# Edge-count keys moved behind the second attention layer's node work, and a store wait taken from VectorE

### What does this kernel compute?

```python
def _gat_conv(x, src, dst, num_nodes, W, a_s, a_d, heads, out_ch):
    h = (x @ W).reshape(-1, heads, out_ch)
    alpha_s = (h * a_s[None]).sum(-1)
    alpha_d = (h * a_d[None]).sum(-1)
    e = alpha_s[src] + alpha_d[dst]
    e = jnp.where(e > 0, e, NEG_SLOPE * e)
    m = jax.ops.segment_max(e, dst, num_segments=num_nodes)
    w = jnp.exp(e - m[dst])
    denom = jax.ops.segment_sum(w, dst, num_segments=num_nodes)
    alpha = w / (denom[dst] + 1e-16)
    out = jax.ops.segment_sum(alpha[:, :, None] * h[src], dst, num_segments=num_nodes)
    return out
...
    x = jax.nn.elu(x)
    x = _gat_conv(x, src, dst, N, W2, a_src2, a_dst2, 1, HIDDEN_DIM)
    x = x[:, 0, :] + b2
    norm = jnp.maximum(jnp.linalg.norm(x, axis=1, keepdims=True), 1e-12)
    return x / norm
...
x = _layernorm(x + _L0_gnn_ref(edge_index, x, ...))      # passes gat1, gat2
x = _layernorm(x + _L1_gnn_ref(x, edge_index, ...))      # passes tc1, tc2
x = _layernorm(x + _L2_gnn_ref(src, dst, x, ...))        # pass pt
x = _layernorm(x + _L3_gnn_ref(x, edge_index), axis=-1)  # gc1, gc2
```

### What was edited?

The keys keep their operations. On VectorE, TensorE and ScalarE they come after the node work of `gat2` (on TensorE and ScalarE also after the tables of `tc1`) instead of before it. GpSimd waits for them ahead of the gathers of `tc1`, which overwrite the edge lists in `rows`; TensorE and VectorE wait until the tiles and PSUM banks of the keys are free again. VectorE, at the end of the network's tail in `gat1` and `gat2`, waits for the last GELU and no longer for the stores of its result. SyncE's wait for these stores, which stood ahead of `pt`, stands ahead of `tc1`.

```diff
--- before.py
+++ after.py
@@ -389,8 +389,7 @@
         def mlp_tail_dve(dve, kind):
             for m in [G - 1] + LATE:
                 mlp_scale(dve, kind, 0, m)
-            for q in range(U):
-                dve.wait_ge(sem(f"mlp_stored{q}"), 16 * (MG // U) * (order(kind) + 1))
+            dve.wait_ge(sem("mlp_gelus"), G * (order(kind) + 1))
 
 
 
@@ -559,6 +558,8 @@
 
         def pass_pool(pool, kind):
             pool.wait_ge(sem("tables_written"), 16 * P * (order(kind) + 1))
+            if kind == "tc1":
+                pool.wait_ge(sem("keys_made"), KTILES)
 
             def step(it, c, first, last):
                 s = c % U
@@ -1556,7 +1557,7 @@
                 if kind in GC:
                     counts_sp(sp, kind)
                     continue
-                if kind == "pt":
+                if kind == "tc1":
                     for q in range(U):
                         sp.wait_ge(sem(f"mlp_stored{q}"), 16 * (G // U))
                 pass_sp(sp, kind)
@@ -1590,12 +1591,13 @@
             windows_pe(pe)
             for kind in KINDS:
                 (pass_pe if kind in SOFT else counts_pe)(pe, kind)
-                if kind == "gat2":
-                    keys_pe(pe)
                 for q in range(P):
                     post_pe(pe, kind, q)
                     if after(kind) in SOFT:
                         tables_pe(pe, after(kind), q)
+                if kind == "gat2":
+                    keys_pe(pe)
+                    pe.wait_ge(sem("keys_kept"), KTILES)
 
         @block.vector
         def _(dve):
@@ -1604,10 +1606,11 @@
             for kind in KINDS:
                 if kind in SOFT:
                     pass_dve(dve, kind)
+                for q in range(P):
+                    post_dve(dve, kind, q)
                 if kind == "gat2":
                     keys_dve(dve)
-                for q in range(P):
-                    post_dve(dve, kind, q)
+                    dve.wait_ge(sem("keys_turned"), KTILES)
 
         @block.scalar
         def _(act):
@@ -1616,12 +1619,12 @@
                 tables_act(act, KINDS[0], q)
             for kind in KINDS:
                 (pass_act if kind in SOFT else counts_act)(act, kind)
-                if kind == "gat2":
-                    keys_act(act)
                 for q in range(P):
                     post_act(act, kind, q)
                     if after(kind) in SOFT:
                         tables_act(act, after(kind), q)
+                if kind == "gat2":
+                    keys_act(act)
 
 
 WEIGHTS = (["L0_gnn_" + w for w in ("a_src1", "a_dst1", "b1", "a_src2", "a_dst2", "b2")]
```

### What did one profiled run look like?

One profiled execution on the slowest core, in us unless ns is written; L12 is line 12 of the kernel. 1 busy time (PEld: TensorE's weight loads), 2 busy tenths in 40 slices (PEclk: granted clock), 3 DMA queues, 4 the chain that ended last, 5 costly groups with the idle time before them and its releaser, 6 DMA issues. The chain is left out here.

```text
span 6295.2 us, 96272 instructions
## 1 busy us (share of the span) xinstructions
PE 4495.7 (71%) x20660; PEld 2925.5 (46%) x20660; DVE 4915.9 (78%) x8350; ACT 2747.7 (44%) x4598; POOL 4175.7 (66%) x4380
## 2 busy tenths in 40 slices
PE   2677777647777763688888758888884777777497
PEld 1455555325555542345455434544543455555265
DVE  5788888658888885699999859999993999999601
ACT  1577777637777773233333323333331333333200
POOL 3777777557777773677777577777774777777400
PEclk9778888768888895798998869899995888888699
DMA  6666666446666661577777557777772777777576
GB/s 227 147 170 167 172 173 168 125 91 167 168 173 167 171 171 55 134 188 180 186 185 179 154 119 182 182 186 184 185 177 48 198 196 200 196 198 197 139 260 214
DMA packets 1543470, 1066.91 MB, mean 169 GB/s; under 512 B 746802, under 2 KB 1360184, under 8 KB 1543344
## 3 DMA queue, kind: packets, MB, share of 16 engines
q1 hardware_dynamic: 1061660, 592.99, 34.5%
q0 software_dynamic: 140192, 282.81, 20.0%
q10 hardware_dynamic: 341492, 189.66, 10.2%
HBM read 686.65 MB, written 463.12 MB: 183 GB/s over the span
## 5 line engine op out<-in xcount | busy, mean ns | idle before, releaser
L572 POOL DMA_INDIRECT rows<-table,ix x4080 | 3885.7, 952 | 1250.1 <-issue 1216.4
L598 PEld LDWEIGHTS ps<-cst,rows 128*128 128x128 f32 x4896 | 755.4, 227 | 495.2 <-issue 495.2
L833 ACT ACTIVATE rows<-ps 128x512 f32<-128x512 f32 x1020 | 607.2, 595 | 851.3 <-PE ps L650 820.0
L816 ACT ACTIVATE arg<-dl 128x512 f32<-128x512 f32 x510 | 319.4, 626 | 1472.6 <-DVE dl L764 1423.7
L722 DVE TENSOR_TENSOR_SCAN ex<-fl,ex,ps 128x512 f32<-128x512 bf16 x510 | 647.7, 1270 | 387.4 <-PE ps L607 386.7
L598 PE MATMUL ps<-cst,rows 128*128 128x128 f32 x4896 | 834.1, 322 | 0.0
L757 DVE TENSOR_TENSOR_SCAN Nx<-ps,Nx,fl 128x512 f32<-128x512 f32 x510 | 648.4, 1271 | 0.0
L797 DVE TENSOR_TENSOR_SCAN num<-ps,num,pv 128x512 f32<-128x512 f32 x510 | 647.7, 1270 | 0.0
L791 DVE TENSOR_TENSOR_SCAN den<-ps,den,wt 128x512 f32<-128x512 f32 x510 | 639.4, 1254 | 0.0
L596 PE MATMUL ps<-cst,rows 128*128 128x128 f32 x1632 | 317.5, 354 | 428.7 <-DMA rows<-table,ix 427.0
L650 PE MATMUL ps<-cst,num 128*128 128x128 f32 x2040 | 558.6, 289 | 0.0
(11 more groups left out here) (266 smaller groups left out, 7758.4 us busy)
## 6 DMA issues: line engine op xcount, KB each, us to landing
ends<-rows ACTq DMA_DIRECT2D x612, 256.0 KB
fl<-flags SPq DMA_DIRECT2D x1020, 128.0 KB
xd<-spread SPq DMA_DIRECT2D x1020, 128.0 KB
counts<-M SPq DMA_DIRECT2D x610, 200.0 KB
ends<-rows SPq DMA_DIRECT2D x408, 256.0 KB
rows<-table,ix POOLq DMA_INDIRECT x4080
TT<-counts SPq DMA_DIRECT2D x12, 3200.0 KB, 11.0
rows<-counts SPq DMA_DIRECT2D x12, 3200.0 KB, 11.2
```

What stands on the lines that cost most here:

```text
L572: pool.indirect_dma_start(out=Gt[s][:, j, h, :], out_offset=None, in_=table[:, :], in_offset=on_axis0(ix[s][:, k:k + 1])) \
L598: last = pe.matmul(cols, rows, ident, start=False, stop=(j == J - 1))
L833: act.activation(O[s][:, :, 2 * k:2 * k + 2, :], pN[:, :].rearrange("p (j c f) -> p c j f", j=2, c=2), ACT.Copy) \
```

### How fast was the old version?

| | before |
|---|---|
| median of 3 runs | 6283.54 us (6283.33 to 6292.15) |
| profiled execution, own time | 6297.02 us |
| its span in the trace | 6295.2 us |
| VectorE busy | 4915.9 us (78%) |
| TensorE busy | 4495.7 us (71%) |
| GpSimd busy | 4175.7 us (66%) |
| ScalarE busy | 2747.7 us (44%) |
| mean granted TensorE clock | 0.837 |

### What did the forecast say?

The prediction took VectorE, alone on gat2's node work between the second and third attention passes, as the bound. Gains of 22.5 + 3.4 = 25.9 us off 6283.5 us gave 6258 us, range 6251 to 6267.

### Did it help?

Change in run time: -0.32%.

The changed kernel takes 6269.94 us as the median of 7 runs (6266.06 to 6270.86), the kernel before 6290.78 us in the 7 runs that stand beside them (6283.33 to 6296.69). The ratio is 0.9968 with a 95% interval of [0.9956, 0.9979]: 20.8 us less by the medians, 13 to 28 us by the interval.

The account below looks back on a forecast made before the run.

Parts of the forecast that it names:

- the base of the sum: Whole kernel: the time before the change, taken as 6283.5 us, from which the gain of 25.9 us was to come off.
- Faster by over 0.2%: Whole kernel: chance 0.93 for this outcome, against 0.05 for within 0.2% and 0.02 for slower by over 0.2%.
- The node work of the second layer starts 22.5 us earlier: In gat2's tail: VectorE waits only for the last GELU, so node work starts at about 2426.2 instead of 2448.67.
- The first layer gains 3.4 us by the store wait alone: In gat1's tail, without keys: last GELU ends at 1248.28, node work started at 1251.74, giving 3.4 us.
- The keys cost nothing behind the node work, with some 3 us to spare: Before the third pass: keys made by about 2528.4, tables landing at about 2531, so GpSimd's new wait costs nothing.
- Everything behind moves by as much: Behind gat2's node work start: all later work, including the third pass, moves 22.5 us earlier too.
- The sum, 25.9 us: Whole kernel: 22.5 us from gat2's tail plus 3.4 us from gat1's tail, 25.9 us of 6283.5.
- The time, 6258 us with 6251 to 6267: Whole kernel: predicted time of 6258 us after the change, with 6251 to 6267 us as the range.
- A lower TensorE clock in the 3,700 us behind: Behind the shifted work: 1% slower would lose 37 us, giving about 6295 us; slower by over 0.2% had chance 0.02.

### Why the prediction missed its range

The kernel became faster because two things stood in front of the node work on VectorE, the one engine that everything there waited for, and both are gone from that place: the making of the edge-count keys, and a wait for the stores of the network's result. The gap between the second and the third pass went from 181.4 to 159.7 us and the gap between the first and the second from 139.7 to 136.6 us, 24.8 us together. Each half alone gave its own part: with the keys moved and the store wait kept the gap in front of the third pass was 163.2 us, and with only the store wait removed the two gaps were 136.1 and 177.6 us.

The step that failed is the base of the sum and the range around it. The forecast took its gain of 25.9 us from 6283.54 us, the median of three runs, as though that were the kernel's time, and it had no term for how far whole executions scatter. Seven runs gave a median of 6290.78 us in its place, and the medians then differed by 20.8 us.

Point by point:

- *Faster by over 0.2%, with a chance of 0.93.* Right: the ratio is 0.9968, and its whole interval, 0.9956 to 0.9979, lies on that side.
- *The node work of the second layer starts 22.5 us earlier.* Right. From the merge that ends the second pass to the first operation of the node work it was 53.53 us (2395.14 to 2448.67) and is 31.03 us (2388.41 to 2419.44): 22.50 us.
- *The first layer gains 3.4 us by the store wait alone.* Right: from the merge that ends the first pass to the node work it was 34.46 us and is 31.03 us, and the whole gap is 3.1 us shorter, and 3.9 us in a second pair of traces, for which both kernels were run again.
- *The keys cost nothing behind the node work, with some 3 us to spare.* The first half held, the margin did not. The forecast moved the 18.8 us of the keys as they stood, with TensorE 2 us behind VectorE at each tile. But TensorE reaches the keys only behind the last tables, and VectorE stands still 3.54 us for its two buffers, so the keys take 21.9 us there. Made 3.9 us longer they lengthened the gap by 3.4 us; made shorter they left it at 160.1 us. The margin is 0.3 to 0.5 us, less than the landing of the targets scatters by (10.58 to 11.66 us in eight traces), so that the keys stayed inside it in both traces is in part luck. GpSimd was also not idle all the time before its first gather, as the forecast had it: it issued the eight scatters of the last part and then waited 6.30 us for the targets.
- *Everything behind moves by as much.* 0.8 us of the 22.5 us are missing at the third pass (21.7 us). From the issue of the targets' store to the gather that waits for it 10.58 us had passed before and 11.41 us after. The kernel before, run again, took 11.26 us, and the changed kernel with longer keys 10.73 us, so this is scatter of a landing and no price of the change.
- *The sum, 25.9 us.* The gaps measured 24.8 us less in the first pair of traces and 25.6 us less in the second pair, so the terms were sized well. The medians differ by 20.8 us, and by 23.1 us when both kernels were run again; the interval of the first comparison, 13 to 28 us, holds all of these.
- *The time, 6258 us with 6251 to 6267.* Wrong. From 6257.6 us (6283.54 - 25.9) to the measured 6269.94 us are 12.3 us. 7.2 us of them are the base (6290.78 - 6283.54), and 5.1 us the difference between the forecast gain and that of the medians (25.9 - 20.8), of which the gaps explain 1.1 us; the other 4.0 us lie within the interval. The size of the base error is itself uncertain: 23 further runs of the kernel before had a median of 6287.44 us, from 6279.28 to 6298.0 us. And the miss is as small as the scatter: the range ended 2.9 us below the measured median, and five further runs of the changed kernel had a median of 6264.32 us, inside it. The table of before held a sign of this scatter: the profiled execution took 6297.02 us, 13.5 us above the median it was listed under.
- *A lower TensorE clock in the 3,700 us behind, as what could turn the gain into a loss.* It did not come. The mean grant is 0.839 after and 0.837 before, and both gaps stand at 0.50, the 1.2 GHz level, in both kernels; the passes are no longer than before.

What makes the passes scatter stays open. Their sums were 5159.5 and 5156.1 us for the kernel before, 5154.6 and 5152.7 us for the changed kernel, and 5173.1 us in the run with the longer keys, which was made on another chip. The granted clock does not order them: the first pass took 1037.1 us at a mean grant of 0.83, 1032.1 us at 0.85, and 1040.0 us at 0.85.

### What carries over to other kernels?

Work that only a later stage needs belongs where its engine waits for something else, and its price there is to be read with all the engines it uses: here GpSimd's first gather left VectorE 23 us for 19 us of keys, but TensorE came to the first tile 6 us after it was ready, and nearly all the margin went. A semaphore wait for a store can be only a stand-in for the end of the computation in front of it; waiting for that, and guarding the buffer where it is next written, gave back 3 to 4 us each time here. Three runs do not fix a time to a few microseconds: even their own spread, 6283.33 to 6292.15 us, less the forecast gain gives 6257.4 to 6266.3 us, which misses 6269.94 us. It is safer to cut the trace at operations that the change does not touch, compare the stretches, and forecast the difference.

### What did the runs show that was not expected?

The stretches between the passes repeat far better than the whole: the gap in front of the third pass was 181.40 us in both traces of the kernel before, and 159.69 and 159.74 us in those of the changed one, and the gap in front of the second pass repeated within 0.2 and 0.6 us, while whole executions of one kernel differ by up to 18.7 us. That 181.40 us came out twice is partly luck: from the first trace to the second the way from the merge to the node work became 0.37 us shorter, the landing of the targets 0.68 us longer and the way from the gather to the first scan 0.34 us shorter. With that a part of the change that timing could not tell from nothing (ratio 0.9994 [0.9985, 1.0004], the store wait alone) was read from one trace as 7.4 us.
